# A two-layer graph network: the stretch between two edge passes in one block, and GpSimd's gathers without a loop

**Profile.** The page is one execution under the profiler, slowest core; times in us unless marked ns, Lnnn a source line. Parts: engine busy times, 40 slices in busy tenths (PEclk is TensorE's granted clock), DMA queues, the critical chain, the costliest instruction groups (busy, mean ns, idle before and its releaser), DMA issues. The chain is left out here.

```text
span 4617.0 us, 106679 instructions
## 1 busy us (share of the span) xinstructions
PE 3391.8 (73%) x22438; PEld 2917.8 (63%) x22439; DVE 3285.6 (71%) x9988; ACT 2894.0 (63%) x8364; POOL 3184.8 (69%) x3424
## 2 busy tenths in 40 slices
PE   6899898989889998998535666666666666666672
PEld 4788787878778887887414555555555555555551
DVE  4788888888888888888864555555556555555557
ACT  3877777777777777777115666666666666666660
POOL 1777777777777777777004777777777777777771
PEclk8999999999999999999656777777777777777765
DMA  4444444444444444444122222222222222222223
GB/s 98 113 110 111 108 112 109 109 109 111 108 111 109 112 109 111 109 112 106 30 80 71 60 59 59 59 60 59 59 60 60 59 60 60 59 59 59 59 59 88
DMA packets 447392, 387.12 MB, mean 84 GB/s; under 512 B 308051, under 2 KB 388918, under 8 KB 447194
## 3 DMA queue, kind: packets, MB, share of 16 engines
q0 software_dynamic: 108048, 239.12, 22.9%
q1 hardware_dynamic: 338426, 143.04, 12.3%
q10 hardware_dynamic: 720, 3.21, 0.2%
HBM read 370.93 MB, written 14.15 MB: 83 GB/s over the span
## 5 line engine op out<-in xcount | busy, mean ns | idle before, releaser
L907 POOL DMA_INDIRECT gatv_rows<-table,gatv_idx x1614 | 1578.2, 978 | 483.3 <-issue 449.8
L907 POOL DMA_INDIRECT gat_rows<-table,gat_idx x1614 | 1532.7, 950 | 483.0 <-issue 442.6
L1091 PE MATMUL gatv_msg<-we,gatv_attrT 128*128 128x132 f32 x3540 | 744.4, 292 | 105.3 <-ACT gatv_hotT L1009 68.2
L1133 PE MATMUL gatv_agg<-gatv_val,gatv_hot 128*128 128x201 f32 x3540 | 708.2, 336 | 11.0 <-DVE acc L1343 10.4
L1133 PE MATMUL gat_agg<-gat_val,gat_hot 128*128 128x144 f32 x3540 | 703.3, 349 | 1.8 <-DVE acc L1343 1.8
L1093 PE MATMUL gatv_msg<-xr,gatv_hotT 128*128 x3540 | 691.8, 277 | 0.0
L1091 PEld LDWEIGHTS gatv_msg<-we,gatv_attrT 128*128 128x128 f32 x3540 | 536.8, 190 | 189.5 <-ACT gatv_hotT L1009 84.9
L1133 PEld LDWEIGHTS gat_agg<-gat_val,gat_hot 128*128 128x128 f32 x3540 | 635.5, 248 | 5.1 <-issue 2.4
L1009 ACT ACTIVATE gat_hotT<-gat_hotT_ps 128x384 bf16<-128x384 f32 x590 | 283.5, 481 | 565.8 <-PE gat_hotT_ps L1068 564.1
L991 ACT ACTIVATE gat_hot<-iota,gat_place 128x128 f32<-128x128 f32 x1770 | 577.5, 390 | 69.7 <-PE gat_agg L1133 59.0
L1014 ACT ACTIVATE gatv_mes<-gatv_mes 128x384 f32<-128x384 f32 x590 | 308.2, 522 | 481.8 <-DVE gatv_mes L1204 455.3
(11 more groups left out here) (286 smaller groups left out, 6122.7 us busy)
## 6 DMA issues: line engine op xcount, KB each, us to landing
gatv_attrT<-in_attrT SPq DMA_DIRECT2D x590, 96.0 KB
gatv_val<-in_attr SPq DMA_DIRECT2D x590, 96.0 KB
gatv_rows<-table,gatv_idx POOLq DMA_INDIRECT x1614
gat_rows<-table,gat_idx POOLq DMA_INDIRECT x1614
gat_res<-resets_r SPq DMA_DIRECT2D x118, 60.5 KB
gatv_res<-resets_r SPq DMA_DIRECT2D x118, 30.2 KB
table<-gatp_stage SPq DMA_DIRECT2D x7, 476.0 KB, 3.1
gatm_own<-table POOLq DMA_DIRECT2D x7, 476.0 KB, 4.2
```

Of the source, the lines that this page charges most:

```text
L907: pool.indirect_dma_start(rows[:, at:at + RW], None, lay.table, bass.IndirectOffsetOnAxis(idx[slot // HALF][:, slot % HALF * GS + j:slot % ...
L1091: pe.matmul(out, attrT[q][:, j * P:(j + 1) * P], t.we[:, :, :].rearrange("k h r -> k (h r)"), start=True, stop=False)
L1133: ins = pe.matmul(agg[q % 2][:, 0:VW], hot[c.slot][:, s, :], val[c.slot][:, s, :], start=j == 0, stop=j == GS - 1)
```

**Old kernel.**

| what | value |
|---|---|
| time, median of 3 runs | 4619.69 us (4619.41 to 4623.14) |
| the profiled execution's own time; its span | 4619.09 us; 4617.0 us |
| busy share: PE, VectorE (DVE), ScalarE (ACT), GpSimd (POOL) | 73%, 71%, 63%, 69% |
| granted TensorE clock, 77 to 2200 us (edges of layer 0) | 0.99 |
| the same, 2200 to 2470 us (between the passes) | 0.61 to 0.63 |
| the same, 2540 to 4570 us (edges of layer 1) | 0.76 |
| gathers of layer 0, GpSimd | 1614, busy 1578.2 us, idle before them 483.3 us |
| gathers of layer 1, GpSimd | 1614, busy 1532.7 us, idle before them 483.0 us |
| VectorE's waits in 2700 to 4500 us for GpSimd's sign that a group has landed (its queue, line 914) | 234.6 us |

**Reference program.**

```python
h = relu(layernorm(x))
# layer 0: GATv2, 4 heads of 32, edge attributes of 64
n = x.shape[0]
deg = segment_sum(1, dst)
loop_attr = segment_sum(edge_attr, dst) / maximum(deg, 1)
xl, xr = h @ Wl + bl, h @ Wr + br            # (n, 4, 32)
ee = concat(edge_attr, loop_attr) @ We
msg = xl[src_a] + xr[dst_a] + ee             # every edge, and one loop edge per node
score = einsum('ehc,hc->eh', leaky_relu(msg, 0.2), att)
alpha = segment_softmax(score, dst_a)
out = segment_sum(alpha * xl[src_a], dst_a) + bias_out
o = out - out.mean(axis=0) * gn_mean_scale
x = x + relu(gn_weight * o / sqrt((o * o).mean(axis=0) + 1e-5) + gn_bias)
# layer 1: GAT, 8 heads of 16
xw = relu(layernorm(x)) @ W
e = leaky_relu(a_s[src_a] + a_d[dst_a], 0.2) # a_s, a_d = xw . att_src, xw . att_dst
x = x + relu(segment_sum(segment_softmax(e) * xw[src_a], dst_a) + bias)
```

**Patch.**

`merge` for layer 0, `graph_norm`, `load_weights` and `project` are replaced by one block, `middle`, whose code is written out without loops. Scores and factors are made by node as before, but GpSimd takes three kinds of wide products (the means, the first sum, the loop edge's row) and the softmax factor is divided before it is multiplied in. The merged nodes are then turned so that features lie on the partitions: sums over nodes come out of ScalarE's accumulators, and graph norm, its bias and ReLU are one activation with a factor and a bias for each partition. The result is turned back, x is added, and layer norm and the second projection follow by quads of 4 windows (13 of them), the projection 6 quads behind. The division by the standard deviation moves behind the projection. x is loaded over the old destination table, and the second table is staged over the sums. In `edges`, GpSimd's gathers are written out for all 538 groups of both layers, with no copy of indices.

```diff
+LAG = 6
+SPREADS = {5: 0, 9: 1}
+ROOTED = {4: 0, 8: 1}
+WEIGHTS = 4
...
-def load_weights(nc, kit, io, t, lay):
...
-def project(nc, kit, io, t, lay):
...
-        idx = [sb(f"idx{i}", [P, HALF * GS], I32) for i in range(2)]
...
-        gathered = [sem(f"gathered{i}") for i in range(4)]
-        landed, listed = sem("landed"), sem("listed")
+        gathered = [kit.sem(f"{lay.n}_gathered{i}", lasting=True) for i in range(4)]
+        landed = sem("landed")
...
-            def sources(h, half, n=HALF):
-                pool.tensor_copy(idx[half][:, 0:n * GS], t.src_k[:, bass.ds(h * HALF * GS, n * GS)]).then_inc(listed, 1)
-            def gather(h, slot, free):
-                if slot % HALF == 0:
-                    pool.wait_ge(listed, h + 1)
+            def gather(group, slot, free):
                 if free is not None:
                     pool.wait_ge(val_made, free)
                 settle(pool)
                 for j in range(GS):
                     at = (slot * GS + j) * RW
                     pool.indirect_dma_start(rows[:, at:at + RW], None, lay.table,
-                                            bass.IndirectOffsetOnAxis(idx[slot // HALF][:, slot % HALF * GS + j:slot % HALF * GS + j + 1],
-                                                                      0)).then_inc(gathered[slot % 4], 16)
+                                            bass.IndirectOffsetOnAxis(t.src_k[:, group * GS + j:group * GS + j + 1], 0)).then_inc(gathered[slot % 4], 16)
             def land(slot, turn):
                 pool.wait_ge(gathered[slot % 4], (turn * (SLOTS // 4) + slot // 4 + 1) * GS * 16)
                 pool.nop(nofuse=True).then_inc(landed, 1)
-            def turn(r, n=SLOTS, first=False):
-                for slot in range(n):
-                    free = None
-                    if not first:
-                        free = nc.values_load_multi_w_load_instructions(
-                            t.ends[0:1, bass.ds((r - 1) * SLOTS + slot, 1)], engines=(POOL,), min_val=1, max_val=KP,
-                            skip_runtime_bounds_check_because="one more than a step's number", bass_reorder=False)[1][0]
-                    gather(2 * r + slot // HALF, slot, free)
-                    if slot:
-                        land(slot - 1, r)
-                    elif not first:
-                        land(SLOTS - 1, r - 1)
-                    if slot == HALF // 2:
-                        sources(2 * r + 1, 1, min(n - HALF, HALF))
-                    if slot == HALF + HALF // 2:
-                        sources(2 * r + 2, 0, HALF)
-            sources(0, 0)
-            turn(0, first=True)
-            with pool.Fori(1, GROUPS // SLOTS) as r:
-                turn(r)
-            turn(GROUPS // SLOTS, TAIL)
-            land(TAIL - 1, GROUPS // SLOTS)
+            for group in range(GROUPS):
+                slot = group % SLOTS
+                free = None
+                if group >= SLOTS:
+                    free = nc.values_load_multi_w_load_instructions(
+                        t.ends[0:1, group - SLOTS:group - SLOTS + 1], engines=(POOL,), min_val=1, max_val=KP,
+                        skip_runtime_bounds_check_because="one more than a step's number", bass_reorder=False)[1][0]
+                gather(group, slot, free)
+                if group:
+                    land((group - 1) % SLOTS, (group - 1) // SLOTS)
+            land((GROUPS - 1) % SLOTS, (GROUPS - 1) // SLOTS)
...
-def add_nodes(pe, t, banks, src, r, first=False):
...
+def middle(nc, kit, io, t, low, lay):
...
+        acc = t.acc[:, :].rearrange("p (w v) -> p w v", v=VW)
+        xr = low.dst_table[:, :].rearrange("p (w r) -> p w r", r=RW)
+        x = low.dst_table[:, 0:WINDOWS * D].rearrange("p (w d) -> p w d", d=D)
+        stage = t.acc[:, 0:WINDOWS * RW1].rearrange("p (w r) -> p w r", r=RW1)
+        sums = acc[:, :, 0:RW].rearrange("p w (h r) -> p w h r", r=R)
+        rows = own[:, :, :].rearrange("p w (h r) -> p w h r", r=R)
+        table = cat[:, 0:RW1].rearrange("p (h r) -> p h r", r=R1)
+        a_dst = lay.dst_table[:, :].rearrange("p (w h) -> p w h", h=H1)
...
+        @block.sync
+        def _(sp):
+            for r in range(CHUNKS):
+                sp.dma_start(own[:, chunk(r), :], low.table[r * CH * P:(r + 1) * CH * P, :].rearrange("(w p) d -> p w d", p=P)).then_inc(own_in[r], 16)
...
+            sp.wait_ge(based, CHUNKS)
+            for i, (a, b) in enumerate(PARTS):
+                sp.dma_start(x[:, a:b, :], io.x[a * P:b * P, :].rearrange("(w p) d -> p w d", p=P)).then_inc(x_in[i], 16)
+            for a, b in STORES:
+                sp.wait_ge(staged, -(-b // 3) if b < WINDOWS else TRIOS)
+                sp.dma_start(lay.table[a * P:b * P, :].rearrange("(w p) d -> p w d", p=P), stage[:, a:b, :]).then_inc(stored, 16)
+                sp.dma_start(io.x1[a * P:b * P, :].rearrange("(w p) d -> p w d", p=P), x[:, a:b, :]).then_inc(stored, 16)
+            sp.wait_ge(stored, 32 * len(STORES))
+        @block.gpsimd
+        def _(pool):
+            def means_of(r):
+                if r >= 2:
+                    pool.wait_ge(turned_ready, 2 * (r - 1))
+                pool.tensor_tensor(mean[r % 2][:, :, :], acc[:, chunk(r), ATTR:ATTR + DE], bc(rc[:, chunk(r), :], P, CH, DE), ALU.mult).then_inc(means, 1)
+            def base(r):
+                pool.wait_ge(own_in[r], 16)
+                if r >= 2:
+                    pool.wait_ge(scored, r - 1)
+                pool.tensor_tensor(mes[r % 2][:, :, :], own[:, chunk(r), :], xr[:, chunk(r), :], ALU.add).then_inc(based, 1)
+            kit.retire(pool, t.over)
+            pool.wait_ge(counted, 2)
+            means_of(0)
+            means_of(1)
+            for r in range(CHUNKS):
+                base(r)
+                if r + 2 < CHUNKS:
+                    means_of(r + 2)
+            pool.wait_ge(vec, ALPHA)
+            for r in range(CHUNKS):
+                pool.tensor_tensor(rows[:, chunk(r), :, 0:C], rows[:, chunk(r), :, 0:C],
+                                   bc(fac[:, 1, chunk(r), :].unsqueeze(3), P, CH, H, C), ALU.mult).then_inc(looped, 1)
...
+            pe.wait_ge(ones_made, 2)
+            turn_means(0)
+            for r in range(CHUNKS):
+                if r + 1 < CHUNKS:
+                    turn_means(r + 1)
+                products(r)
+            pe.wait_ge(added, 3 * CHUNKS)
+            for q in range(QUADS):
+                turn_nodes(q)
+            pe.wait_ge(weighed, WEIGHTS)
+            for q in range(QUADS):
+                turn_back(q)
+                if q >= 2:
+                    turn_h(q - 2)
+                if q >= LAG:
+                    project(q - LAG)
+            for q in range(QUADS - 2, QUADS):
+                turn_h(q)
+            for q in range(QUADS - LAG, QUADS):
+                project(q)
+        @block.scalar
+        def _(act):
...
+            def keep_nodes(q):
+                act.wait_ge(gT_turned, q + 1)
+                n = min(columns(q).stop, NODES) - columns(q).start
+                ins = act.activation(gT[:, columns(q).start:columns(q).start + n], gT_ps[q % 2][:, 0:n], ACT.Copy, accum_out=total[:, q:q + 1])
+                if columns(q).stop > NODES:
+                    ins = act.activation(gT[:, NODES:NP], gT_ps[q % 2][:, n:n + NP - NODES], ACT.Copy)
+                ins.then_inc(gT_kept, 1)
+            def apply(q):
+                act.activation(gT[:, columns(q)], gT[:, columns(q)], ACT.Relu, bias=col[:, 4:5], scale=col[:, 3:4]).then_inc(y_made, 1)
+            def normalise(q):
+                act.wait_ge(centred, 2 * (q + 1))
+                if q >= 2:
+                    act.wait_ge(h_turned, q - 1)
+                for i, w in enumerate(range(quad(q).start, quad(q).stop)):
+                    act.activation(hn[q % 2][:, i, :], x[:, w, :], ACT.Relu, bias=nm[:, w:w + 1])
+                    ins = act.activation(junk[:, w * D:(w + 1) * D], x[:, w, :], ACT.Square, bias=nm[:, w:w + 1], accum_out=var[:, w:w + 1])
+                ins.then_inc(h_made, 1)
+            def root(g):
+                act.wait_ge(stds, g + 1)
+                act.activation(std[:, windows_of(g)], std[:, windows_of(g)], ACT.Sqrt).then_inc(rooted, 1)
+            for r in range(CHUNKS):
+                keep_means(r)
+            act.wait_ge(vec, DOWN)
+            act.activation(fac[:, :, :, :], down[:, :, :, :], ACT.Exp).then_inc(grown, 1)
+            for q in range(QUADS):
+                keep_nodes(q)
+            act.wait_ge(gT_kept, QUADS)
+            act.wait_ge(colsum, 4)
+            half = NODES // 2
+            for i in range(2):
+                act.activation(junk[:, i * half:(i + 1) * half], gT[:, i * half:(i + 1) * half], ACT.Square, bias=col[:, 1:2], accum_out=part[:, i:i + 1]).then_inc(squared, 1)
+            act.wait_ge(affine, 2)
+            act.activation(col[:, 2:3], col[:, 2:3], ACT.Sqrt).then_inc(affine, 1)
+            act.wait_ge(affine, 6)
```

(149 more changed lines are left out.)

405 lines of the change are left out of this document (157 added, 248 removed).

**After the run.** The edit saved 2.7% of the run time.

The kernel takes 4498.17 us (median of 4 runs, 4491.29 to 4501.12) against 4619.86 us before on the same chip: a ratio of 0.9733 (95% interval 0.9716 to 0.975), 121.7 us less. The forecast was 4508 us, in a range of 4475 to 4550. The profiled execution took 4501.12 us, the longest of the four; its span is 4499.4 us.

The account below looks back on a forecast made before the run. GpSimd bounds both edge passes; everything between them is on the path, falling from about 251 to about 145 us. 4619.7 - 106 - 11 gives about 4503, put at 4508 us for possibly slow GpSimd products; range 4475 to 4550.

Parts of the forecast that it names:

- pitch of 1.25 us: Edge passes: GpSimd's gathers run at a fixed 0.94 us plus a 0.30 gap, also across loop turns; 1.33 with a copy.
- 136 copies: Edge passes: 68 copies of indices in each pass cost 0.08 us each on GpSimd, so removing them saves 11 us.
- feared stalls: Edge passes: instruction fetches might stall 3228 gathers by 0.1 us each, losing 320 us, about 4830 us; chance of slower 0.06.
- GpSimd never waits for the others: Edge passes: GpSimd waits for no other engine, so it is the bound in both passes.
- Start, scores and factors: New block's scoring phase: TensorE's 98 passes, about 34 us; with start, clearing of semaphores and factors some 52 us.
- the allowance of 18 us for the rest: Scoring phase: time for start, clearing of semaphores and factors, beyond TensorE's 34 us of the 52.
- Scaling and joining: Between the passes: 14 VectorE operations of 896 columns at 1.1 us, 15 us, plus 3 for the last turns.
- may be slow: Between the passes: GpSimd's wide products have no measured row, so the forecast was raised from about 4503 to 4508 us.
- Totals, squares and the small steps: Between the passes: totals, ScalarE's squares over 6250 columns at about 1 ns each and small steps take 12 us.
- The last phase at ScalarE's pace: End of the new block: 98 ScalarE activations of 128 columns at 390 ns, 38 us; 13 of 512 add 7.
- Draining and storing: End of the new block: draining the pipeline and storing add 15 us.

**Why the prediction was right, and which of its terms were not.**

**The main cause.** The kernel got 121.7 us faster; of the 117.6 us between the two profiled executions 99.4 came from between the two edge passes, where nothing else runs, and 12.8 from the gathers. The main cause is less work and fewer dependent steps for VectorE between the passes. Before, VectorE did most of the work there in long dependent chains: it was busy 165.5 of 251 us. Now it is busy 100.2 of 149.7, and in the kernel with all of GpSimd's products given back to VectorE 104.5 of 146.2, so 61 us of its work are gone. Merging was 109.3 us with VectorE busy for 89.5. In the new block with all of GpSimd's products on VectorE, but without the separate passes for division and bias and with the small steps done once for all 49 windows, scores and joining take 70.7 us, and VectorE is busy for 65.3. So 24 of those 39 us are VectorE's work that is gone, and 14 are waits that are gone. Graph norm had 28 passes of 896 columns, 28 us on VectorE; they became one activation for each group of 4 windows (a quad) on ScalarE and one sum that VectorE needs anyway.

**Not from joining the blocks, for the most part.** The same instructions in three blocks took a stretch of 159.7 us, and with parameters, weights and x1 loaded late, as before, 169.0: 19 of the 101 us. The other 82 are what is left when these are taken off: 40 in merging, 24 in the norm, 18 in weights and projection. VectorE's busy time fell there by 27, 24 and 12 us, 63 of the 82; the rest is time in which it waited. No run puts the old passes back one by one. The nearest one, with graph norm applied by node as three operations a quad on VectorE, added 20 us of its work, took 8 us from ScalarE and cost only 5.5 us of time. ScalarE sets the pace of that phase in the changed kernel, so what a single pass on VectorE is worth there is less than its length, and the split of the 82 us between less work and shorter chains stays open beyond the busy times. The old blocks also ran in loops and the new one is written out. That was not tested by a run either, but the trace of the kernel before leaves little to it: in the whole stretch VectorE's idle times that ended for nothing the profile shows, as a loop's turn would, sum to 0.7 us.

**Not from the fifth engine.** Giving all 21 wide products of GpSimd to VectorE left the stretch at 146.2 us, against 146.8 for the changed kernel on that chip. GpSimd's first 14 products saved 2.4 us of scores on that chip (42.5 us against 44.9), and its last 7 cost more than that: with only those on VectorE joining took 25.8 us, against 29.0 for the changed kernel on the same chip.

**The gathers.** The prediction said that GpSimd's pitch of 1.25 us bounds both passes, that the loop costs nothing and that only its 136 copies do, 0.08 us each, 11 us in all. The profiles show 12.8. With the loop and its copies put back, the kernel was 107.2 us under the one before instead of 121.7; with the copies back and no loop, 104.2. The gathers of both passes took 4115.0 and 4114.1 us in these two. So the loop is free, and a copy costs 0.1 us or a little more. Against two kernels without copies on that chip (4100.8 and 4095.4 us) the 136 copies come to 13 to 20 us, where 11 were forecast. The feared stalls of thousands of instructions written out did not come: the gap before a gather stayed at 0.30 to 0.31 us. That GpSimd never waits for the others held as well: in the edge passes before, no gap that ended with another engine's work or a transfer was over 0.3 us, the gap that is there anyway.

**The terms between the passes.** The prediction's terms add up to 142 us, which it gave as about 145, and the profile has 149.7. The sum came out near because misses cancelled, and that part is luck.
- Start, scores and factors: 52 forecast, 44.6 measured. TensorE did set the pace, at 4.57 us a chunk, and was busy for 32.4 us (34 forecast); the allowance of 18 us for the rest was too large, it took 12.
- Scaling and joining: 18 forecast, 29.8 measured. This is the step that failed. The prediction took 14 operations of 896 columns at 1.1 us, as in the kernel before, where GpSimd did no arithmetic there. Seven of them ran beside GpSimd's products and took 2.58 us, starting 2.5 us apart instead of 1.0: that is 10.5 of the 11.8 us that were missing. The 5 us that the prediction added because GpSimd's products "may be slow" lie on the right side, but it named no wait of VectorE for GpSimd.
- Totals, squares and the small steps: 12 forecast, 10 measured.
- The last phase at ScalarE's pace: 45 forecast, 44.5 measured, with the engine right and the prices not. The 390 ns of an activation of 128 columns overlap the next, which starts 0.29 us later, so the 98 take 28 us and not 38. Reading the accumulator, 49 times 0.09 us, was not in the sum, the 13 activations of 512 columns take 0.70 us each and not 0.54, and ScalarE waited for some 3 us.
- Draining and storing: 15 forecast, 20.9 measured; in it the DMA engines are busy for 90% of the time, with VectorE at 6.9 us and ScalarE at 0.9.

**What to carry to other kernels.**

Where one engine carries a stretch in dependent steps, first strike passes out (fold a division and a bias into a factor, put the axis of a norm on the partitions so that factor, bias and ReLU are one instruction), and only then spread the rest over engines. Before giving GpSimd a share of VectorE's products, see whether VectorE's two inputs both come from SBUF while GpSimd reads there too. And when an experiment moves work to another engine, look at the idle time inside it before believing its verdict. With GpSimd's products on VectorE and each chunk's means behind the scores the stretch was 168.1 us, with the means ahead 146.2: the place in the queue cost 22 us, the work nothing.

**What the runs showed of the hardware.**

- While GpSimd multiplies 896 columns, each engine starts one operation every 2.5 us: VectorE's takes 2.58 us instead of 1.08, GpSimd's 7 take 17.61. Two operations in 2.5 us from both engines is slower than two in 2.0 from VectorE alone. The Trainium skill, "SBUF — State Buffer", section "Who interferes with whom", says that a VectorE instruction with two SBUF inputs contends with a GpSimd instruction that reads SBUF, and that the port pair they share is locked, so that the second waits for the first. By that rule, the two would alternate; the trace agrees, with one of each every 2.5 us. How long GpSimd's product takes by itself no run shows.
- The same shows in the scores. VectorE's product of two SBUF inputs of 896 columns took 1.09 us by itself and 1.81 us when GpSimd's product of 448 columns began 0.07 us before it:

```profile
2228.47 0.94 POOL L1263 TENSOR_TENSOR m_mean<-acc,m_rc 128x448 f32<-128x448 f32 x1
2228.54 1.81 DVE L1465 SCALAR_TENSOR_TENSOR m_mes<-m_mes,m_wide_att 128x896 f32<-128x896 f32 x1
```

- For one sum of 924 columns GpSimd needed 2.13 us, where VectorE needed 1.11 for the same sum (the line below is from the kernel with GpSimd's products on VectorE and the means ahead). The Trainium skill, "GPSIMD Engine Reference", section "Performance versus the Vector engine", gives a ratio of 1.96 for an addition of 2048 columns; here it is 1.9.

```profile
2217.59 1.11 DVE L1430 TENSOR_TENSOR m_mes<-m_own,xr 128x924 f32<-128x924 f32 x1
```

- A gather took a median of 944 ns on one chip and 947 ns on another. Over 3228 gathers on the engine that bounds the kernel these 3 ns are 10 us, and the kernel before took 4619.9 and 4630.2 us on these two. Whether that is the whole of the difference was not tested.
